# Three classes of late expert tiles and one fetch moved ahead of the last stores, in a fused attention and mixture-of-experts kernel

**Trace summary.** One profiled execution on the slowest core, in us unless ns is written; L12 is line 12 of the kernel. 1 busy time (PEld: TensorE's weight loads), 2 busy tenths in 40 slices (PEclk: granted clock), 3 DMA queues, 4 the chain that ended last, 5 costly groups with the idle time before them and its releaser, 6 DMA issues.

```text
span 667.9 us, 23411 instructions
## 1 busy us (share of the span) xinstructions
PE 647.3 (97%) x9380; PEld 552.2 (83%) x9380; DVE 529.4 (79%) x1568; ACT 446.4 (67%) x888; POOL 250.3 (37%) x285
## 2 busy tenths in 40 slices
PE   7999999999999999999999999999989999999995
PEld 6788878888888888788888888887779999999983
DVE  6877888887898788888878987888888788566684
ACT  5766685679557766866785577577646666666656
POOL 6400014135114312340352143123305767766675
PEclk9999999999999999999999999999999999999999
DMA  7440010011101000100111010001041234354446
GB/s 221 147 89 2 3 34 18 18 35 34 33 12 58 18 19 19 50 18 18 34 35 34 12 38 6 18 20 34 2 114 35 74 102 130 105 152 137 148 147 193
DMA packets 46956, 40.30 MB, mean 60 GB/s; under 512 B 9153, under 2 KB 41537, under 8 KB 46849
## 3 DMA queue, kind: packets, MB, share of 16 engines
q1 hardware_dynamic: 37264, 25.78, 14.1%
q0 software_dynamic: 4784, 10.39, 4.6%
q10 hardware_dynamic: 4800, 2.62, 1.4%
HBM read 23.12 MB, written 15.66 MB: 58 GB/s over the span
## 4 chain that ended last, share of the span: by engine, by line
PE 70%; DVE 15%; ACT 9%; issue 2%; DMA 1%; POOL 1%; DVEq 0%; SPq 0%; ACTq 0%; POOLq 0%
PE banks_o L786 9%; PE banks_sc L603 5%; PE banks_o L580 5%; PE bank_u L616 4%; PE banks_o L595 3%; PE bank_q L460 3%; PE bank_q L464 3%; PE bank_q L461 3%; DVE work L1345 3%; PE bank_u L573 3%; PE bank_k L460 2%; PE banks_sc L474 2%; ACT work L974 2%; PE banks_sc L460 2%; PE bank_k L464 2%
## 5 line engine op out<-in xcount | busy, mean ns | idle before, releaser
L1804 POOL DMA_INDIRECT routed_rows<-routed,slot x64 | 63.1, 985 | 139.6 <-DVE slot L1341 104.7
L897 ACT ACTIVATE work<-bank_u 128x384 f32<-128x384 f32 x64 | 31.4, 491 | 71.9 <-PE bank_u L616 71.6
L1361 DVE TENSOR_TENSOR work<-banks_sc,causal 128x1024 f32<-128x1024 f32 x64 | 77.7, 1215 | 0.0
L786 PE MATMUL banks_o<-w,work 128*128 x624 | 76.2, 276 | 0.1
L786 PEld LDWEIGHTS banks_o<-w,work 128*128 128x128 f32 x624 | 73.0, 192 | 0.5 <-issue 0.3
L580 PE MATMUL banks_o<-v_aug,work 128*64 128x65 f32 x2048 | 70.7, 222 | 0.0
L580 PEld LDWEIGHTS banks_o<-v_aug,work 128*64 128x64 f32 x2048 | 65.3, 138 | 0.0
L1345 DVE SCALAR_TENSOR_TENSOR work<-bank_k,work 128x512 f32<-128x512 f32 x64 | 44.1, 689 | 21.0 <-ACT work L974 21.0
L1345 DVE SCALAR_TENSOR_TENSOR work<-bank_q,work 128x512 f32<-128x512 f32 x64 | 43.9, 686 | 18.8 <-ACT work L968 18.4
L603 PE MATMUL banks_sc<-work 64*64 64x128 f32 (+1 forms) x2048 | 55.4, 246 | 3.3 <-DVE oT_lo L1216 2.5
L1794 POOL TENSOR_TENSOR gT_lo<-work,gT_hi 128x512 fp32r<-128x512 f32 x28 | 37.2, 1348 | 50.4 <-DVE gT_hi L1275 50.4
(11 more groups left out here) (336 smaller groups left out, 1825.9 us busy)
## 6 DMA issues: line engine op xcount, KB each, us to landing
work<-in_L_attn_x SPq DMA_DIRECT2D x16, 256.0 KB, 3.1
xg_more<-routed_rows SPq DMA_DIRECT2D x20, 132.0 KB, 2.3
work<-routed_rows SPq DMA_DIRECT2D x19, 132.0 KB, 2.3
stage<-in_L_ffn_w SPq DMA_DIRECT2D x8, 256.0 KB, 2.7
moe_input<-routed SPq DMA_DIRECT2D x8, 256.0 KB, 2.2
work<-moe_input ACTq DMA_DIRECT2D x8, 256.0 KB
v_aug<-expert_results SPq DMA_DIRECT2D x4, 512.0 KB, 6.3
out<-work SPq DMA_DIRECT2D x6, 256.0 KB, 4.3
```

The costliest lines, as they stand in the source:

```text
L786: mm = pe.matmul(Y[t % 2][:, blk(k)], hTe[t % 2][:, f, blk(k)], w2[:, bass.ds(e[t] * F + f * D, D)], start=(f == 0), stop=(f == NF - 1))
L1361: dve.tensor_tensor(am_all.rearrange("p (x m) s -> p x (m s)", m=2), sc_banks.rearrange("p (x s) -> p x s", s=2 * P), causal[:, :, :].rear ...
L1804: pool.indirect_dma_start(rows_d, bass.IndirectOffsetOnAxis(slot[:, k, c:c + 1], 0), routed[:, c, k, :], None).then_inc(sct, 16)
```

**Timings so far.**

- median of 3 runs: 670.93 us (670.41 to 671.26)
- the profiled execution's own time: 669.67 us
- its span in the profile: 667.9 us
- TensorE busy: 647.3 us, 97% of the span
- VectorE busy: 529.4 us, 79%
- ScalarE busy: 446.4 us, 67%
- GpSimd busy: 250.3 us, 37%
- start to start of the second layer's matmuls, tile after tile, from 541.00 us: 3.75, 3.60, 3.94, 3.61, 3.74, 4.09, 3.39 us
- last scatter of results: start, landing: 650.56 us, 652.8 us

**Computes.**

```python
x = _layernorm(x + attention_block(x))           # linear attention (16 heads) + GELU MLP
gate = softmax(x @ gate_w + gate_b)
topv, topi = top_k(gate, 2)
topv = topv / topv.sum(-1, keepdims=True)
y = sum over the two chosen experts e of topv_e * (relu(x @ w1[e] + b1[e]) @ w2[e] + b2[e])
out = _layernorm(x + y)
```

**Modification.** The plan of the late tiles gets a third class: tiles that the first seven sequences fill or begin come ahead of the rest, so that all results of the seventh sequence are stored after tile 34. Its pairs are fetched then, as one unit of four chunks, and VectorE adds them (two more operations of 512 elements) in place of TensorE. The store of unit 0 is issued in front of the wait for tiles 35 to 38. Only the two half units of the eighth sequence remain behind the last store; there are 9 units in place of 10. The wait for the stores of all tiles is now split tile by tile. Planning grows: the arrays over two classes (16 columns) are over three (24 columns), one more count per expert is taken in the last sequence, one more comparison and reduction counts its tiles, and two more small operations bring the third class's expert number back. One subtraction whose result the next one overwrote is dropped.

```diff
+CLASSES = 3
+SETTLED_NEXT = 2 * T * (B - 1) // WIDE + E - 1
-UNITS = [(b, 0, CH) for b in range(B - 2)] + [(b, c, CH // 2) for b in (B - 2, B - 1) for c in (0, CH // 2)]
-TURN = list(range(10))
-BY_PE = list(range(3, 10))
+UNITS = [(b, 0, CH) for b in range(B - 1)] + [(B - 1, c, CH // 2) for c in (0, CH // 2)]
+TURN = list(range(len(UNITS)))
+BY_DVE = [0, 1, 2, B - 2]
+BY_PE = [u for u in TURN if u not in BY_DVE]
...
-        le2 = take(REST * 2 * E, 12 * T).rearrange("p (t e) -> p t e", e=2 * E)
+        le2 = take(REST * CLASSES * E, 12 * T).rearrange("p (t e) -> p t e", e=CLASSES * E)
...
-            bk = (bkB, bkY, bkF, bkE, bkA, bkH, bkG)[BY_PE.index(u)]
+            bk = (bkB, bkY, bkF, bkA, bkH)[BY_PE.index(u)]
...
+            def stored(t):
+                sp.wait_ge(res_st[t % RING], 32 * (t // RING + 1))
+
             for u in range(B - 2):
                 load_unit(u)
-            for n in range(RING):
-                sp.wait_ge(res_st[n], 32 * len(range(n, TILES, RING)))
-            for u in range(B - 2, len(UNITS)):
+            for t in range(SETTLED, SETTLED_NEXT):
+                stored(t)
+            load_unit(B - 2)
+            store_unit(0)
+            for t in range(SETTLED_NEXT, TILES):
+                stored(t)
+            for u in range(B - 1, len(UNITS)):
                 load_unit(u)
-            for u in TURN:
+            for u in TURN[1:]:
                 store_unit(u)
...
-            for u in BY_PE[-4:]:
+            for u in BY_PE[-2:]:
                 unit_x3(u)
-            for u in BY_PE[-4:]:
+            for u in BY_PE[-2:]:
                 unit_sum(u)
...
                     then(dve.tensor_scalar(second[:, 0:n], en[:, 0:n], float(E), -float(E), ALU.is_ge, ALU.mult))
+                    then(dve.tensor_scalar(third[:, 0:n], en[:, 0:n], float(2 * E), -float(E), ALU.is_ge, ALU.mult))
                     then(dve.tensor_tensor(en[:, 0:n], en[:, 0:n], second[:, 0:n], ALU.add))
+                    then(dve.tensor_tensor(en[:, 0:n], en[:, 0:n], third[:, 0:n], ALU.add))
...
+            def plan_next():
+
+                then(dve.scalar_tensor_tensor(out=cnt7[:, :], in0=iota_e[:, :], scalar=-float(REGION), in1=base[:, :],
+                                              op0=ALU.mult, op1=ALU.add))
...
                 tiles_by_expert(cnt6, start[:, E:2 * E])
-                then(dve.tensor_tensor(nt2[:, 0:E], start[:, E:2 * E], start[:, 0:E], ALU.subtract))
-                then(dve.tensor_tensor(step2[:, 0:E], start[:, E:2 * E], start[:, 0:E], ALU.subtract))
-                then(dve.tensor_tensor(step2[:, :], start[:, 1:2 * E + 1], start[:, 0:2 * E], ALU.subtract))
+                tiles_by_expert(cnt7, start[:, 2 * E:3 * E])
+                then(dve.tensor_tensor(nt2[:, 0:2 * E], start[:, E:3 * E], start[:, 0:2 * E], ALU.subtract))
+                then(dve.tensor_tensor(step2[:, :], start[:, 1:3 * E + 1], start[:, 0:3 * E], ALU.subtract))
...
             place(B - 2, bkB)
+            plan_next()
             w1_stage(2)
...
             for u in TURN[2:]:
+                if u == B - 2:
+                    unit_both(u)
                 unit_stats(u)
```

More of the change, by code:

```diff
@@ L160, in build @@
         assert SETTLED + RING == TILES and spot[0] <= 11 * T
-        le2 = take(REST * 2 * E, 12 * T).rearrange("p (t e) -> p t e", e=2 * E)
-        assert spot[0] <= 13 * T
+        le2 = take(REST * CLASSES * E, 12 * T).rearrange("p (t e) -> p t e", e=CLASSES * E)
+        assert spot[0] <= 14 * T
         hTe = [take(NF * WIDE, 0 if n == 0 else None).rearrange("p (f r) -> p f r", f=NF) for n in range(2)]
@@ L204, in build @@
         cnt = sb("cnt", [P, E])
-        start = sb("start", [P, 2 * E + 1])
+        start = sb("start", [P, CLASSES * E + 1])
         cnt6 = sb("cnt6", [P, E])
-        step2 = sb("step2", [P, 2 * E])
-        nt2 = sb("nt2", [P, 2 * E])
-        ntc2 = sb("ntc2", [P, 2 * E])
+        cnt7 = sb("cnt7", [P, E])
+        step2 = sb("step2", [P, CLASSES * E])
+        nt2 = sb("nt2", [P, CLASSES * E])
+        ntc2 = sb("ntc2", [P, CLASSES * E])
         low_c = sb("low_c", [P, E])
@@ L213, in build @@
         ntc = sb("ntc", [P, E])
-        one_e = sb("one_e", [P, 2 * E])
+        one_e = sb("one_e", [P, CLASSES * E])
         probe = sb("probe", [P, 2])
@@ L219, in build @@
         cx = sb("cx", [P, TILES])
-        second = sb("second", [P, TILES])
+        second = sb("second", [P, REST])
+        third = sb("third", [P, REST])
         tile_e = sb("tile_e", [P, TILES], I32)
@@ L292, in build @@
         PLAN_EARLY = PLAN_ROWS + 4
-        PLAN_CLASSES = PLAN_EARLY + 5
+        PLAN_CLASSES = PLAN_EARLY + 1 + 6
         PLAN_PADS = PLAN_CLASSES + 2
-        PLAN_DONE = PLAN_PADS + 16
+        PLAN_DONE = PLAN_PADS + 18
         HALF = NF // 2
@@ L1541, in plan_counts @@
                 tiles_by_expert(cnt, nt[:, :])
-                then(dve.tensor_tensor(nt2[:, E:2 * E], nt[:, :], start[:, E:2 * E], ALU.subtract))
+                then(dve.tensor_tensor(nt2[:, 2 * E:3 * E], nt[:, :], start[:, 2 * E:3 * E], ALU.subtract))
                 then(dve.tensor_tensor_scan(ntc2[:, :], one_e[:, :], nt2[:, :], 0.0, ALU.mult, ALU.add))
@@ L1553, in plan_padding @@
                 assert planned[0] == PLAN_PADS, planned
-            dve.memset(start[:, 2 * E:2 * E + 1], 0.0)
+            dve.memset(start[:, 3 * E:3 * E + 1], 0.0)
             dve.memset(probe[:, :], 0.0)
@@ L1650, in unit_both @@
                 unit_first(u)
-                unit_second(u, u + 1)
+                unit_second(u, BY_DVE.index(u) + 1)
             def unit_stats(u):
```

**After the run.** Change in run time: +0.20%.

| | before | after |
|---|---|---|
| median | 670.46 us (669.96 to 671.26, 14 runs) | 671.81 us (671.42 to 673.03, 14 runs) |
| the profiled execution's own time | 669.67 us | 671.64 us |
| its span | 667.9 us | 669.3 us |

The ratio is 1.0020, interval 1.0012 to 1.0028: the change makes the kernel 1.35 us slower, 0.8 to 1.9 us by the interval.

What follows compares the result with a forecast made beforehand. TensorE sets the pace from tile 17, held up by VectorE's planning; ScalarE's normalising bounds the end. Planning 1.45 us later, end 0.65 us earlier: net 0.8 us slower, 671.7 us, range 670.2 to 672.8.

Steps and rivals of the forecast that it cites:

- TensorE sets the pace: Expert phase from tile 17 on: whatever delays TensorE earlier in the phase reaches the end in full.
- The plan would cost 1.45 us: VectorE's planning of the late tiles: the longer planning holds up TensorE, 1.45 us later in sum.
- the third count: Late-tile planning: one more comparison and reduction, less a dropped subtraction, 0.45 us, of which idle time absorbs perhaps 0.2.
- the widening and the two new operations: Late-tile planning: three operations and one reduction go from 352 to 528 wide, 0.7 us; two third-class operations add 0.4.
- The early count of the seventh sequence: Planning on VectorE: the added early count costs 0.1 us.
- The fixed part in the estimate: Widened planning operations: an estimated 0.15 us each is fixed, so going from 352 to 528 elements adds about 0.18 us.
- The end is bound by ScalarE: Kernel's end: ScalarE normalises 28 chunks nearly without gap, so fewer late fetches let it end only 0.45 us earlier.
- the last stores: Kernel's end: fewer bytes queued behind the last output store may give 0.2 us.
- The strongest way to the other side: Planning falls into VectorE's slack, freed transfers shorten last landings by over a microsecond: 669.4 us; chance of faster 0.14.

**Why the prediction was right, and which term was off.**

**The main cause.** The kernel went from 670.46 to 671.81 us (ratio 1.0020, 1.0012 to 1.0028) because VectorE's planning of the late tiles, which holds up TensorE, got longer: while the plan was computed, the second layer of the tiles fell 1.40 us further behind. With the plan of three classes alone and the old end the kernel was 0.25% slower (0.16 to 0.35%), 1.7 us; with the new end alone and the old plan it was 0.08% faster (interval from 0.17% faster to 0.01% slower), 0.5 us. (That kernel fetched the results of the first sequence in place of those of the seventh, in the same size, as its plan does not have the seventh's ready by then; its output for the seventh sequence is not the reference's.) Together they give the measured sum.

**TensorE sets the pace, and what delays it is kept.** The prediction said that a delay of the planned tiles reaches the end in full. It did: the second layer of tile 15 started 2.14 us later than before, and GpSimd's last scatter 2.18 us later (652.74 against 650.56). That the two agree so closely is in part luck: in the trace of the longer plan alone the delay was 1.85 us at tile 15 and 1.46 us at the last scatter (652.02), so the tiles in between can differ by some tenths from one execution to the next.

**The plan would cost 1.45 us.** The trace shows 1.40 us between tile 8 and tile 15. By its terms: the third count was put at 0.25 net of slack and made 0.38 (0.07 at the first tile behind it, 0.48 at the next, 0.02 more, and 0.19 of that came back at the one after); the widening and the two new operations were put at 1.1 and made 0.52 and 0.49. The early count of the seventh sequence was put at 0.1 us; the tiles behind it show 0.04, and that was gone again before the late tiles were planned. So the sum came out closer than its terms, which missed in both directions. The fixed part in the estimate held: 352 elements took 0.52 us and 528 took 0.70, that is 1.02 ns for one more element and about 0.16 us that no width takes away. In the Trainium skill, "VectorE: DVE Perf Modes", the section on the trn2 errata gives `(N+151)/0.96` for an fp32 tensor_tensor, by which 352 elements come to an estimated 0.52 us and 528 to 0.71 us; the trace agrees (0.52 and 0.70 to 0.71). The same stretch grew by 1.40 to 1.46 us in three more traces of kernels with the longer plan, and by 1.88 us in the trace of the longer plan alone, where two of the small operations took 0.41 and 0.37 us in place of 0.18 and the 0.19 us did not come back; so 1.4 us is a good value and not a fixed one.

**The end is bound by ScalarE, and gives 0.45 us there.** The prediction held that the fetches of 4.38 us behind the last store are not the bound: ScalarE has 28 chunks to normalise from the moment GpSimd is done with its last scatter, nearly without a gap. (To be exact, it waits for the inverse roots that GpSimd computes behind that scatter: the scatter ended at 651.52 us before and ScalarE began at 652.89.) Shown: the fetches behind the last store went from four to two and the normalising only from 10.66 to 10.25 us, 0.41 us, by the gaps between the last half units.

**The term that was off: the last stores.** 0.2 us was expected from fewer bytes behind the last output store. In the span it was 0.38 us (4.35 to 3.97 us behind ScalarE's last operation), so the whole end gave 0.79 us of span. This is no chance of one trace: it took 3.93 to 4.03 us in all five kernels that fetch the seventh sequence early, and 4.35 to 4.42 us in the three that do not. But the execution's time did not follow its span: in the kernels with the four-chunk unit for the seventh sequence it was 2.11 to 2.33 us longer than the span, in all others 1.73 to 1.76. With that 0.6 us taken off, 0.2 us is left of the 0.79, where the prediction had 0.65; the run with the new end alone gave 0.5 us, with 1.1 faster to 0.1 slower in its interval. Net, 1.40 less 0.2 is 1.2 us, beside 0.8 predicted and 1.35 measured (0.8 to 1.9). With the seventh sequence fetched as early, but as two half units added by TensorE, the difference was 1.73 us again; with the early store of the first unit taken back it stayed at 2.13. So it belongs to the four-chunk unit or to what comes with it, VectorE's addition in place of TensorE's above all, and not to the store. What the chip does in that time, ahead of the first or behind the last recorded instruction, is open.

**The strongest way to the other side** was that slack between tiles swallows the planning, and that the freed transfers shorten the last landings by over a microsecond. The first happened only for 0.19 us, and not at all in one trace; of the second, 0.38 us was seen in the span.

**What the profile suggested wrongly.** The two traces differ by 0.74 us from 13 us on, since one select on GpSimd took 1.31 us in place of 0.30. It is tempting to count this as the change's. With that select and the other operations on the masks moved ahead of the first normalisation's inverse root in both kernels, the change cost a ratio of 1.0020 all the same (671.53 against 670.10 us). And the kernel with the new end alone has that lag in its trace (0.68 us at tile 8), yet a median span 1.0 us below that of the kernel before. So the outcome does not need the lag. Whether it is chance is not settled: of the six traces with the masks in their old place, the four with the early fetch of the seventh sequence start 0.64 us or more late and the two without do not. The traced execution of the kernel before was also a short one: its span was 667.9 us, where the median of 33 other executions was 668.6 us; that of the changed kernel, 669.3, was at its median (669.4).

**What to carry to other kernels.**

Planning that runs on an engine beside a bound pipeline is not free when the pipeline's handover passes through that engine: look for the planning's own lines in the chain of waits, and price each new operation by its fixed part (0.16 us here) before its elements. Work that is moved off the end's waits pays only to the extent that the engine which is next in line has gaps: here 0.4 us of gaps for 1.4 us of planning. And a gain of some tenths in the span is to be checked against the timed executions, since the part outside the span can move too.

**What the runs showed of the hardware.**

**GpSimd and VectorE held each other up at the start.** A select of 64 elements on GpSimd took 0.30 us in two traces, 0.70 in one and 1.31 in three (where the masks were not moved), with the same program order and starts within 0.05 us. In the trace after it waited for VectorE's subtractions; then VectorE's operation on 8 elements waited for GpSimd. In the changed kernel with the store of the first unit back in its turn that operation took 3.07 us, from 12.34 to 15.41, while GpSimd's subtraction and fill ran, and the fill ended at 15.38:

```profile
12.34 3.07 DVE L1603 TENSOR_SCALAR base<-iota_e 128x8 f32<-128x8 f32 x1
...
13.52 1.86 POOL L1876 MEMSET work<- 128x2112 f32 x1
```

It took 3.07 us in two more traces. There VectorE's next operation still started at 13.38 and 13.40 us, as in the trace where this one took 1.26 us (13.41), so the longer record cost nothing by itself.

The Trainium skill, "SBUF — State Buffer", section "Who interferes with whom", says that the two engines share a port pair, that a VectorE instruction with two SBUF inputs contends with a GpSimd one that reads SBUF, and that the one that issues first holds the pair while the other is blocked. The select's end at 9.25, 0.11 us behind the end of VectorE's third subtraction with two SBUF inputs, agrees that one engine is blocked by the other. The order does not show in the records: the select is the one recorded as started first (7.94 against 8.06 us), and it waited through three VectorE operations.

**A late landing in the start-up can cost TensorE's clock.** In the profiled execution of the kernel with the store of the first unit in its turn (673.43 us, while its median is 671.59) GpSimd issued the store of the padding rows at 15.98 us, VectorE waited for its landing until 22.88, and TensorE stood idle for 1.92 us:

```profile
22.88 0.23 DVE L1397 COPY state<-bank_u 128x65 f32<-128x65 f32 x1 [1.29 <-DMA routed_rows<-work]
...
23.16 1.01 PE L606 MATMUL banks_o<-state,work 64*64 64x65 f32 x24 [1.92 <-DVE state L1397]
```

In the stretches from 20 to 28 us of that trace (busy time of PE, PEld, DVE, ACT and POOL, then the granted clock, DMA share and GB/s) the clock then falls to 0.50, the 1.2 GHz level:

```profile
22.00:24.00 2.00, 0.84 (x28) 0.74 (x32) 0.68 (x3) 0.00 (x0) 1.76 (x3) 0.90 0.01 2
24.00:26.00 2.00, 2.00 (x44) 1.88 (x36) 1.52 (x4) 0.00 (x0) 1.92 (x3) 0.50 0.01 4
26.00:28.00 2.00, 2.00 (x9) 1.63 (x8) 1.79 (x5) 1.09 (x2) 0.02 (x1) 0.75 0.37 118
```

In the kernel before the clock is 1.00 throughout 20 to 30 us. The lag behind before grew from 0.87 us at 19 us to 3.30 us at 33 us and stayed. The late issue alone does not do it: in the traces of three other kernels, the changed one among them, the same store was issued at 15.84 to 15.88 us and landed 5.1 to 5.5 us later, VectorE did not wait for it, and the clock stayed at 1.00. Here the landing took 6.9 us. It took 7.0 us in the changed kernel with the masks first, where the store was issued at 14.20; there TensorE stood idle for 1.12 us and the clock stayed at 1.00. Why the landing takes longer in some executions is open.

**The time outside the span is a property of the kernel.** It was within 0.12 us from one execution to the next in four kernels, and larger by 0.4 to 0.6 us in the median and scattered over 0.7 to 1.2 us in the four with the four-chunk unit. In these four TensorE's last matmul ends 9.3 to 9.4 us ahead of the end of the span, and in the others 7.6 to 8.0 us. Whether that has to do with it was not tested.
